# The last keys and values from wide matmuls with the rows stationary, and another order of the prologue

**Profile.** How to read it: one execution, slowest core, us unless ns; L and a number is a source line. 1 busy time by engine, 2 the same in 40 slices (tenths; PEclk the granted TensorE clock), 3 DMA queues, 4 the chain that set the end, 5 groups by cost and what they waited for, 6 DMA issues and landing times.

```text
span 810.5 us, 16035 instructions
## 1 busy us (share of the span) xinstructions
PE 770.1 (95%) x5945; PEld 610.0 (75%) x5945; DVE 496.1 (61%) x917; ACT 329.2 (41%) x644; POOL 356.8 (44%) x444
## 2 busy tenths in 40 slices
PE   6999999999999999999999999889987878999997
PEld 5788788888888888888888888745754447887885
DVE  4830546645755664664575566647599987666564
ACT  4321624434343343434334233221454465455452
POOL 3504565745746655574674662700499400000000
PEclk9986999999999999999999999999999999999999
DMA  8321121120120211112012013200020003444442
GB/s 319 122 105 52 56 73 42 56 86 30 55 84 29 84 55 46 67 55 84 29 55 84 29 33 157 95 2 0 1 79 1 1 27 117 144 142 139 141 137 113
DMA packets 18098, 61.38 MB, mean 76 GB/s; under 512 B 2192, under 2 KB 4880, under 8 KB 15120
## 3 DMA queue, kind: packets, MB, share of 16 engines
q1 hardware_dynamic: 18064, 60.90, 22.1%
HBM read 58.80 MB, written 2.10 MB: 75 GB/s over the span
## 4 chain that ended last, share of the span: by engine, by line
PE 84%; DVE 10%; ACT 2%; issue 2%; DMA 1%; DVEq 0%; SPq 0%; ACTq 0%
PE bank L479 71%; PE bank L686 3%; PE bank L518 3%; PE bank L535 2%; DVE p L1322 1%; DVE Pn L1139 1%; PE bank L526 1%; DVE hqsq L1286 1%; DVE dq L1284 1%; DVE s L1320 1%; DVE m L1313 1%; DVE lg L1310 1%; DMA ctxs<-in_ctx 1%; ACT pbd L975 1%; PE bank L658 0%
## 5 line engine op out<-in xcount | busy, mean ns | idle before, releaser
L479 PE MATMUL bank<-ctxT,wkT 128*128 128x512 f32 x768 | 188.8, 396 | 7.5 <-DVE ctxT L1105 7.5
L479 PE MATMUL bank<-wvT,ctxT 128*128 128x512 f32 x768 | 189.3, 396 | 0.0
L479 PEld LDWEIGHTS bank<-ctxT,wkT 128*128 128x128 f32 x768 | 141.9, 190 | 35.4 <-issue 7.4
L479 PEld LDWEIGHTS bank<-wvT,ctxT 128*128 128x128 f32 x768 | 140.9, 188 | 27.6
L389 POOL TENSOR_TENSOR ctxT<-ctxs,ctxT 128x2048 fp32r<-128x2048 f32 x15 | 69.1, 4606 | 100.5 <-ACT ctxT L848 100.5
L479 PE MATMUL bank<-xn3T,wT 128*128 128x512 f32 x384 | 92.2, 392 | 2.9 <-issue 2.9
L844 ACT COPY V<-bank 128x512 f32<-128x512 f32 x64 | 37.6, 587 | 137.8 <-PE bank L479 137.5
L1139 DVE TENSOR_TENSOR Pn<-bank,biasmask 128x257 f32<-128x257 f32 x128 | 49.8, 421 | 69.7 <-PE bank L479 45.7
L1156 DVE COPY PT<-bank 128x512 f32<-128x512 f32 x64 | 43.9, 688 | 77.5 <-PE bank L518 77.5
L479 PEld LDWEIGHTS bank<-xn3T,wT 128*128 128x128 f32 x384 | 71.9, 188 | 19.6 <-issue 3.7
L907 ACT ACTIVATE Pn<-Pn,nmax 128x257 f32<-128x257 f32 x128 | 63.9, 503 | 51.1 <-DVE nmax L1144 51.1
(11 more groups left out here) (145 smaller groups left out, 1045.4 us busy)
## 6 DMA issues: line engine op xcount, KB each, us to landing
ctxs<-in_ctx SPq DMA_DIRECT2D x15, 1024.0 KB, 4.8
w_int<-in_ffn_w SPq DMA_DIRECT2D x24, 512.0 KB, 3.6
w_scan<-in_ffn_w SPq DMA_DIRECT2D x16, 576.0 KB, 3.7
w_int<-in_ffn_w SPq DMA_DIRECT2D x24, 256.0 KB, 2.6
xres<-in_x_bt SPq DMA_DIRECT2D x2, 1024.0 KB, 11.0
xres<-in_x_tb SPq DMA_DIRECT2D x1, 2048.0 KB, 8.9
out<-xres SPq DMA_DIRECT2D x4, 512.0 KB, 3.1
masku<-in_mask SPq DMA_DIRECT2D x16, 64.2 KB, 4.3
```

The lines of the kernel that those rows point to most:

```text
L479: ins = pe.matmul(dst, lhs(a), rhs(b), start=first and n == 0, stop=last and n == len(passes) - 1)
```

**Old kernel.**

- time, three runs: 811.15 us median (810.05 to 814.46)
- profiled execution: 812.34 us, span 810.5 us, mean granted clock 0.98
- PE busy: 770.1 us, 95% of the span
- DVE, POOL, ACT busy: 496.1, 356.8, 329.2 us
- chain that ended last: PE 84%, DVE 10%, ACT 2%
- first scores of step 0: 83.56 us from the start of the span
- GpSimd's first blocking of queries: starts at 60.42 us, after 25.50 us of waiting for the tail's keys (DVE ktail L1129)

**Task.**

```python
q = (layernorm(x) @ Wq.T + bq)          # 32 batches, 32 tokens, 16 heads of 32
k = (ctx_1024 @ Wk.T + bk)              # 257 rows in each batch
v = (ctx_1024 @ Wv.T + bv)
weights = softmax(q @ k.T * scale + relative_bias, masked)
x = x + (weights @ v) @ Wo.T + bo
...
x = x + attention(layernorm(x))         # second block
x = x + ffn(layernorm(x))               # third block, integer weights
```

**Modification.** The tail's rows become the stationary operand: the high and low part of 32 columns and 64 columns of zeros make 128 columns, against which the weights stream, 512 columns at a time, so that the two tail products are 8 matmuls each. Their results are copied from PSUM, transposed in blocks of 128, and the parts added on VectorE. The first four turns of the tokens move ahead of the last quarter of the first values; the first token statistics move ahead of the low parts of the keys on VectorE; the split of the second context and of the tail move earlier on their engines; the wait for the second queries' copies moves from before the first step to before its values. The diff, without the declarations of semaphores:

```diff
@@ -128,7 +128,8 @@
         rsum = R.put("rsum", [P, 2, G])
         w_scan = R.put("w_scan", [P, WK], I32)
         ctails = R.put("ctails", [P, DC, NB])
-        ctailT = R.put("ctailT", [P, 2, DC, NB], F32R)
+        ctailT = R.put("ctailT", [P, DC, 4, NB], F32R)
+        ktailf = R.put("ktailf", [P, G, NB])
 
 
         R = Region(p_at, m_at - p_at)
...
@@ -136,6 +137,7 @@
         wv_s = R.put("wv_s", [P, DC, D])
         wqT = Region(p_at, m_at - p_at).put("wqT", [P, 2, DC, D], F32R)
         wq_s = Region(v_at + 4 * DC * D).put("wq_s", [P, DC, D])
+        tails = Region(v_at + 4 * DC * D).put("tails", [P, 2, D])
         xnT = Region(o_at, kt_at - o_at).put("xnT", [P, 2, DC, BANK], F32R)
 
 
...
@@ -268,6 +271,7 @@
             for m in range(DC):
                 sp.dma_start(wk_s[:, m, :], wk[:, m, :]).then_inc(wk_in[m], 16)
                 sp.dma_start(ctxs[:, m, :], ctx_in[0, :, m, :]).then_inc(c0_in[m], 16)
+            sp.dma_start(ctails[:], ctail_in).then_inc(tail_in, 16)
             for k in range(2):
                 sp.dma_start(wv_s[:, 2 * k:2 * k + 2, :], wv[:, 2 * k:2 * k + 2, :]).then_inc(wv_in[k], 16)
             sp.dma_start(biases[:], qkv_bias).then_inc(bias_in, 16)
...
@@ -276,7 +280,6 @@
                              ).then_inc(x_in[half], 16)
                 if half == 0:
                     sp.dma_start(wq_s[:], wq).then_inc(wq_in, 16)
-            sp.dma_start(ctails[:], ctail_in).then_inc(tail_in, 16)
             load_mask(0)
             for t in range(T):
                 src = bass.AP(rel_rev.tensor, MAX_REL - t, [[REL, HG], [HG * REL, G], [1, S]])
...
@@ -366,6 +369,7 @@
                 link(pool.affine_select(out=eye32[:], in_=eye32[:], compare_op=ALU.not_equal, fill=1.0,
                                         base=-Q32 * k, pattern=[[-1, Q32]], channel_multiplier=1))
             pool.tensor_scalar(halfneg[:], blockmask[:], -0.5, None, ALU.mult).then_inc(const_made, 1)
+            pool.memset(ctailT[:, :, 2:4, :].bitcast(F32), 0.0).then_inc(ct_zero, 1)
             for part in range(2):
                 pool.memset(kT[:, part, :, :, S:SP_].bitcast(F32), 0.0)
                 ins = pool.memset(qbd[:, part].bitcast(F32), 0.0)
...
@@ -407,6 +411,9 @@
                                                  qbd[rows, HI, b, :, cols].bitcast(F32), ALU.subtract)
                 ins.then_inc(pool_step, 1)
                 wait_alone(pool, pool_step, 2 * q + (n0 + 1))
+                if before:
+                    pool.wait_ge(kk_lo, 1)
+                    pool.wait_ge(kt_lo, 4)
                 for part in range(2):
                     ins = pool.tensor_copy(kT[:, part, :, :, SF], ktail[:, part, :, bass.ds(2 * q, 2)])
                 ins.then_inc(qbd_made, 1)
...
@@ -431,12 +438,10 @@
             mask_made(0, True)
             pool.wait_ge(relb_in, 16 * T)
             bias_made(0, True)
+            split_ctx(1, 1)
+            pool.wait_ge(cx_lo, 1)
             pool.wait_ge(q_made, G)
-            pool.wait_ge(kk_lo, 1)
-            pool.wait_ge(kt_lo, 4)
-            pool.wait_ge(bm_made, 2)
             block_queries(0, True)
-            split_ctx(1, 1)
 
             def step(p, par, ctx_more=True):
                 if ctx_more:
...
@@ -553,26 +558,11 @@
                 keys(q, 2, 1 - par)
                 scores(p, 7, first)
                 keys(q, 3, 1 - par)
+                if first:
+                    pe.wait_ge(q_made, 2 * G)
                 for i in range(4):
                     values(q, i, 1 - par)
                     probs_turn(p, i)
-
-
-            for m in range(DC):
-                pe.wait_ge(wk_lo, m + 1)
-                pe.wait_ge(c0_lo, m + 1)
-                for g in range(G):
-                    ins = mm3(bank[g][:], lambda a: wkT[:, a, m, g * P:(g + 1) * P],
-                              lambda b: ctxT[0][:, b, m, :], m == 0, m == DC - 1)
-                    if m == DC - 1:
-                        ins.then_inc(k_filled, 1)
-            for m in range(DC):
-                pe.wait_ge(wv_lo, m + 1)
-                for i in range(4):
-                    ins = mm3(bank[4 + i][:], lambda a: ctxT[0][:, a, m, i * P:(i + 1) * P],
-                              lambda b: wvT[:, b, m, :], m == 0, m == DC - 1)
-                    if m == DC - 1:
-                        ins.then_inc(v_filled, 1)
 
             def turn_x(n):
                 half, k = divmod(n, DC)
...
@@ -600,9 +590,26 @@
                     if k == DC - 1:
                         ins.then_inc(q_filled, 1)
 
+
             pe.wait_ge(const_made, 2)
-            for n in range(DC):
-                turn_x(n)
+            for m in range(DC):
+                pe.wait_ge(wk_lo, m + 1)
+                pe.wait_ge(c0_lo, m + 1)
+                for g in range(G):
+                    ins = mm3(bank[g][:], lambda a: wkT[:, a, m, g * P:(g + 1) * P],
+                              lambda b: ctxT[0][:, b, m, :], m == 0, m == DC - 1)
+                    if m == DC - 1:
+                        ins.then_inc(k_filled, 1)
+            for m in range(DC):
+                if m == DC - 1:
+                    for n in range(DC):
+                        turn_x(n)
+                pe.wait_ge(wv_lo, m + 1)
+                for i in range(4):
+                    ins = mm3(bank[4 + i][:], lambda a: ctxT[0][:, a, m, i * P:(i + 1) * P],
+                              lambda b: wvT[:, b, m, :], m == 0, m == DC - 1)
+                    if m == DC - 1:
+                        ins.then_inc(v_filled, 1)
             queries(0, 0)
             queries(0, 1)
             turn_x(4)
...
@@ -611,23 +618,26 @@
             queries(0, 3)
             turn_x(6)
             turn_x(7)
+
             pe.wait_ge(ct_lo, 1)
-            pe.wait_ge(xt_lo, DC + 1)
-            for g in range(G):
+            pe.wait_ge(ct_zero, 1)
+            for n, w in enumerate((wkT, wvT)):
+                pe.wait_ge(xt_lo, DC + 1 + n)
                 for m in range(DC):
-                    ins = mm3(bank[0][:, g * NB:(g + 1) * NB], lambda a: wkT[:, a, m, g * P:(g + 1) * P],
-                              lambda b: ctailT[:, b, m, :], m == 0, m == DC - 1)
-            ins.then_inc(kk_filled, 1)
-            pe.wait_ge(xt_lo, DC + 2)
-            for g in range(G):
-                for m in range(DC):
-                    ins = mm3(bank[1][:, g * NB:(g + 1) * NB], lambda a: wvT[:, a, m, g * P:(g + 1) * P],
-                              lambda b: ctailT[:, b, m, :], m == 0, m == DC - 1)
-            ins.then_inc(vt_filled, 1)
-            for k in range(DC):
+                    for part in range(2):
+                        ins = pe.matmul(bank[n][:], ctailT[:, m].rearrange("p c b -> p (c b)"), w[:, part, m, :],
+                                        start=m == 0 and part == 0, stop=m == DC - 1 and part == 1)
+                ins.then_inc(tail_filled, 1)
+            queries(1, 0)
+            for n in range(2):
+                pe.wait_ge(tail_moved, n + 1)
+                pe.wait_ge(q_made, n + 1)
+                for g in range(G):
+                    ins = pe.transpose(bank[4 + n][:, g * P:(g + 1) * P], tails[:, n, g * P:(g + 1) * P], ident[:])
+                ins.then_inc(tail_turned, 1)
+            for k in range(1, DC):
                 queries(1, k)
 
-            pe.wait_ge(q_made, 2 * G)
             pe.wait_ge(vt_made, 1)
             pe.wait_ge(kk_lo, 1)
             step(0, 0, first=True)
...
@@ -855,6 +865,8 @@
             for m in range(DC):
                 act.wait_ge(wv_in[m // 2], 16)
                 act.copy(wvT[:, HI, m, :], wv_s[:, m, :]).then_inc(wv_hi, 1)
+            act.wait_ge(tail_in, 16)
+            act.copy(ctailT[:, :, HI], ctails[:]).then_inc(ct_hi, 1)
             act.wait_ge(bias_in, 16)
             for g in range(G):
                 keys_hi(0, g, bank[g])
...
@@ -875,29 +887,27 @@
                                bias=bqs[:, g:g + 1], scale=SCALE).then_inc(q_made, 1)
 
             sqrt_(0, 1)
+            for n in range(DC):
+                x_hi(n)
             for i in range(4):
                 values_out(0, 0, i, bank[4 + i])
-            act.wait_ge(tail_in, 16)
-            act.copy(ctailT[:, HI], ctails[:]).then_inc(ct_hi, 1)
-            for n in range(DC):
-                x_hi(n)
+            ctx_hi(1, 1)
             sqrt_(1, 2)
             x_hi(4)
             x_hi(5)
             act.wait_ge(bq_made, 1)
+            queries_out(0)
+            queries_out(1)
             x_hi(6)
             x_hi(7)
-            for n in range(G):
-                queries_out(n)
-            act.wait_ge(kk_filled, 1)
-            for g in range(G):
-                ins = act.activation(ktail[:, HI, g, :], bank[0][:, g * NB:(g + 1) * NB], ACT.Identity,
-                                     bias=bkc[:, g:g + 1])
-            ins.then_inc(kk_hi, 1)
-            act.wait_ge(vt_filled, 1)
-            act.copy(vtailT[:].rearrange("p b g -> p g b"),
```

(57 more changed lines are left out.)

**Forecast.** TensorE was taken to bound the prologue; 12.8 us from the tail, 2.3 from the second queries, 1.6 and 0.78 from gap and wait made 17.5 us together. Predicted 793.6 us, 8 times in 10 between 790.5 and 798.5.

**After the run.** Change in run time: -1.6%.

The changed kernel takes 799.21 us (median of 4 runs, 798.08 to 799.55) against 810.6 us (809.94 to 814.46) for the kernel before, whose three runs have a fourth here: a ratio of 0.9835, 95% interval 0.9812 to 0.9859 (the two medians by themselves give 0.986). It is faster, by less than was forecast: 799.21 is 5.6 us above the predicted 793.6 and 0.7 us above the top of the range; the ratio times 811.15 gives 797.8.

The account below looks back on a forecast made before the run.

Parts of the forecast that it names:

- TensorE bounds the prologue: Ahead of the first attention step TensorE works almost without a break, so what the prologue loses should come off the end.
- The tail, 16 wide matmuls and 8 transposes for 96 narrow matmuls: Last keys and values on TensorE: 17.7 us removed, 3.9 us of matmuls and 1.0 us of transposes added; about 12.8 saved.
- The second queries give back 2.3 us: The 48 matmuls of the second queries take 11.7 us instead of 14.03 if the wide matmuls keep the clock up.
- The way to no change at all: Clock falls in the transposes, stays at half through tail and queries; waits eat other gains: about 811 us; within 0.5%: 0.03.
- The gap ahead of the first queries: Turning tokens inside the first values fills the 1.84 us gap ahead of the first queries, of which 1.6 us is counted.
- the wait ahead of the first scores: The 0.78 us wait for the queries' bank ahead of the first scores goes, since it moves behind the keys.
- The longer way of the tail's keys: The keys' sum passes ScalarE, TensorE, VectorE and ScalarE before GpSimd; three quarters of the second queries cover that.
- The second statistics may wait up to 1 us for ScalarE: Second statistics may wait behind the context's split, up to 1 us, set beside the first queries' gain by a steadier clock.

**Why the time fell, and why by less than predicted.**

The main cause of the gain: the last keys and values (the tail: row 257 of each of the 32 batches) come from 16 matmuls of 512 columns with the rows stationary, instead of 96 of 32 columns. On TensorE they and their transposes take 4.60 us instead of 17.74. Put alone into the kernel before, the new tail gave a ratio of 0.9881 (0.9842 to 0.992); the new orders alone, with the narrow tail kept, gave 1.0028 (1.0002 to 1.0054), while the whole change gave 0.9835 (0.9812 to 0.9859).

The main cause of the shortfall: the change also moved GpSimd's split of the second context (one subtraction of 128 x 2048 numbers, 4.56 us, that makes the context's low part) to where VectorE works out the layer norm statistics of the second half of the tokens. One tiny product in them stood still for 4.42 us, and TensorE waited for it.

Point by point:

- **TensorE bounds the prologue, and what it saves there comes off the end.** Right. The first scores moved from 83.56 to 68.69 us, 14.87 us, and the span from 810.5 to 797.8, 12.7 us. Of the difference, about 1.6 us stands in the first 24 matmuls of the feed-forward part, 7.34 us instead of 5.75. It is not the change's for sure: the same 24 took 7.06 with the orders alone, and 5.75 both with the wide tail alone and with the changed kernel's split moved behind the statistics. Why it varies stays open.
- **The tail, 16 wide matmuls and 8 transposes for 96 narrow matmuls, saves 12.8 us.** Right: 13.14.
- **The second queries give back 2.3 us, since the clock stays up.** Right: 48 matmuls took 14.03 us before and 2.95 + 8.63 = 11.58 after, 2.45 less. The granted clock was 0.50 in the narrow tail's values and 1.00 in the wide tail. With the narrow tail and all else as changed the clock was 0.50 again and the queries took 13.90 us; with the wide tail alone they took 2.96 + 8.61. The way to no change at all, a clock that falls in the transposes and stays at half, did not come: it was 1.00 in the 36 queries behind them too.
- **The gap ahead of the first queries gives 1.6 us, the wait ahead of the first scores 0.78.** Right. From the start of the first values to the first queries it was 35.73 - 21.10 = 14.63 us before and 33.25 - 20.06 = 13.19 after, 1.44 less, and the first scores follow the queries without a wait. It is not shown that the new order earned all of the 1.44: with the wide tail alone, in the old order, the stretch took 33.34 - 19.54 = 13.80.
- **The longer way of the tail's keys, over ScalarE, TensorE, VectorE and ScalarE to GpSimd, is covered by the second queries.** Right. GpSimd waited 0.74 us for these keys and had them in place at 62.17 us, ahead of the first scores at 68.69.
- **The second statistics may wait up to 1 us for ScalarE behind the context's copy, made up by a steadier clock in the first queries.** This step failed, in the size and in the mechanism. VectorE waited only 0.49 us for ScalarE. It then stood 4.42 us in a product of 128 x 4 numbers that otherwise takes 0.16, because GpSimd's split of the second context, 4.56 us, had just begun. TensorE waited 4.21 us for the tokens instead of 0.58, and did the next 12 matmuls in 5.00 us instead of 3.03, at a granted clock of 0.56. That is 3.6 + 2.0 = 5.6 us that the sum had put at nothing, while the gains that it counted came to 17.8 us on TensorE against 17.5. The first 24 matmuls of the queries did get faster by 1.6 us (7.39 to 5.75), but that is not shown to be the new order's: with the wide tail alone, in the old order, they took 5.85. With nothing changed but that the split starts after the statistics, the product took 0.16 us, the wait was gone, the first scores started at 62.73 us and the kernel took 793.53 us, a ratio of 0.9778 (0.9736 to 0.982).

I could have read this before: in the kernel before, VectorE's low part of the tail, a difference of two tiles in SBUF, took 2.08 us while GpSimd added the biases. In the changed kernel it took 0.28, with no such instruction beside it. The rows of the kernel before, then that of the changed kernel:

```profile
30.57 4.36 POOL L427 TENSOR_TENSOR biasmask<-relbias,maskf 128x1028 f32<-128x1028 f32 x2 [2.02 <-DMA relbias<-in_rel_rev]
33.00 2.08 DVE L1121 TENSOR_TENSOR ctailT<-ctails,ctailT 128x128 fp32r<-128x128 f32 x1 [2.81 <-ACT ctailT L881]
```

```profile
15.41 0.28 DVE L1122 TENSOR_TENSOR ctailT<-ctails,ctailT 128x128 fp32r<-128x128 f32 x1
```

The gap of 1.84 us ahead of the first queries came in part from this block. With the wide tail alone, where the same difference took 1.25 us, the gap was 1.01: both are 0.83 us shorter.

```profile
31.44 1.25 DVE L1126 TENSOR_TENSOR ctailT<-ctails,ctailT 128x128 fp32r<-128x128 f32 x1 [2.26 <-ACT ctailT L888]
33.34 5.85 PE L483 MATMUL bank<-xnT,wqT 128*128 128x512 f32 x24 [1.01 <-DVE xnT L1102]
```

The Trainium skill states the rule, in "SBUF — State Buffer", section "SBUF: two separate sides": GpSimd and VectorE, the latter when it has two SBUF inputs or runs in a mode that uses two ports, share a pair of ports, and whichever starts first holds it for its whole instruction. The traces agree: 4.42 us beside a split of 4.56, and 0.69 us, unharmed, for a VectorE operation with one input in PSUM beside the same split. Two tile inputs are not needed: with the orders alone, an addition of a constant to 128 x 4 numbers took 1.27 us beside a GpSimd subtraction of 1.29 that had begun 0.05 us earlier, and 0.17 in the second statistics, where GpSimd stood idle.

```profile
23.94 1.29 POOL L384 TENSOR_TENSOR wqT<-wq_s,wqT 128x512 fp32r<-128x512 f32 x1
23.99 1.27 DVE L1077 TENSOR_SCALAR ve<-mv 128x4 f32<-128x4 f32 x1
```

About 1.2 us of the earlier first scores is no effect of the change: the first 48 matmuls took 13.79, 13.91 and 13.93 us in three of the five profiled executions and 12.61 and 12.50 in the other two, the changed kernel and the one with the tail alone, although TensorE's code for this stretch is the same in all of them. It does not go with the orders of the other engines either: the changed kernel shares them there with two of the slow ones, and the one with the tail alone with the kernel before. The difference stands in the first matmuls after the start; its cause stays open.

**What to carry to other kernels.**

A product with few columns is worth turning around so that the few rows become the stationary operand and the wide weights stream: here 96 short matmuls became 16 long ones, 17.74 us became 4.60 with the transposes, and what followed kept the full clock. When work is moved to another place on GpSimd, look which VectorE operations run beside it there: a tiny one in a chain that TensorE waits for can cost as much as the whole GpSimd instruction. Price a wait of TensorE with the matmuls after it as well; here waits of 2.40 and 4.21 us cost another 2.6 and 2.0, and one of 2.13 us, with the wide tail alone, cost nothing more (3.02 us for the next 12).

**What the runs showed that I had not expected.**

- A VectorE product of 512 numbers in all stood for 4.42 us beside a 4.56 us GpSimd instruction, with the same lengths in the changed kernel and with its orders alone, and took 0.16 us with the GpSimd instruction starting 3.7 us later.
- With the wide tail alone, TensorE ran 12 matmuls after a wait of 2.40 us at a granted clock of 0.50, 5.49 us instead of 2.92, although it had been busy before but for 0.78 us ahead of six scores. In the same kernel a wait of 2.13 us was followed by a granted clock of 1.00.
